# Macaron transformer layer on eight cores: second-LN rows asked for later, weight loads ranked ahead, some transfers moved to GpSimd's queue

### What is the reference?

```python
x = x + 0.5 * ffn(layernorm(x))                  # shared expert (+ routed experts by prob)
x = x + attn_block(layernorm(x))
x = x + 0.5 * ffn(layernorm(x))

def attn_block(tokens):                          # 16 heads, causal-by-head mask, distance bias
    x = layernorm(tokens + attention(tokens), ln1_g, ln1_b)
    y = relu(x @ W1 + b1) @ W2 + b2              # W1 1024 x 4096
    return layernorm(y + x, ln2_g, ln2_b)        # the second LN

def ffn(xf):
    out_shared = square(relu(xf @ Ws1)) @ Ws2    # Ws1 1024 x 512
    prob = trunc(top-2 softmax weights)          # zero unless a weight is exactly 1
    ...
    return out_shared + out_routed
```

### What was edited?

It changes the planner's ranks and predecessors, and moves the issue of three kinds of transfer from `sync_main` to `pool_main`, with the same waits and the same shapes. The first `x1_again` now stands behind the last output-projection product of block 0 in the plan; the lateness assumed for those of block 3 is 10 us. Weight issues of `s1`, `s2` and of the first three `w1` pieces of blocks 1 to 3 get smaller ranks.

```diff
-                self.op(("out", b, tt), {"SP": 1.7}, [("moe_out", b, tt, 0), ("moe_out", b, tt, 1)], 2, late=2.0)
-        self.op(("xn3_store", b), {"SP": 3.5}, [("l3_tr", b, 3)], 6, late=4.0)
+                self.op(("out", b, tt), {"POOL": 1.7}, [("moe_out", b, tt, 0), ("moe_out", b, tt, 1)],
+                        10 if b == 2 else 2, late=2.0)
+        self.op(("xn3_store", b), {"POOL": 3.5}, [("l3_tr", b, 3)], 20 if b == 2 else 6, late=4.0)
...
             if b == 3:
-                self.op(("x1_again", b, tt), {"SP": 1.8}, [("scores", 510), ("x1_again", 2, 3)], 60, late=4.0)
+                self.op(("x1_again", b, tt), {"SP": 1.8}, [("scores", 510), ("x1_again", 2, 3)], 60, late=10.0)
             else:
-                more = [("z", b, tt - 1)] if tt else [("out", b - 1, 2)] if b else [("bo", 2)]
+                more = [("z", b, tt - 1)] if tt else [("out", b - 1, 2)] if b else [("bo", 2), ("wo_row", 0, 3, 1)]
...
-                self.op(("z_load", b, tt), {"SP": 1.8}, [("z_store", b, tt)] + more, 3, late=2.2)
+                self.op(("z_load", b, tt), {"POOL": 1.8}, [("z_store", b, tt)] + more, 3, late=2.2)
...
             o = self.op(("issue", name), {"POOL" if name[0] == "Wq1" else "SP": 3.2}, behind,
-                        {"wo": 1, "ga": 3, "s1": 5, "s2": 5}.get(name[0], 8))
+                        {"wo": 1, "ga": 3, "s1": 2, "s2": 3}.get(
+                            name[0], 2 if name[0] == "w1" and name[1] and name[2] < 3 else 8))
...
# sync_main: the branches "z_load", "xn3_store" and "out" are removed
# pool_main, after the weight copies:
+    for st in P.steps:
+        kind = st[0]
+        if P.where[st] != "POOL":
+            continue
+        if kind == "z_load":
...
+            po.dma_start(K.zt(b, tt), K.z_d[128 * i:128 * i + 128, :]).then_inc(S.d_out[tt], 16)
+        elif kind == "xn3_store":
...
+            po.dma_start(as8(K.xn3_d)[:, :, 512 * b:512 * b + 512], as8(K.xn3t(b))).then_inc(S.d_xn3, 16)
+        elif kind == "out":
...
+            po.dma_start(K.out_d[128 * i:128 * i + 128, :], K.zt(b, tt)).then_inc(S.d_out[tt], 16)
```

### What does the profiler show before the change?

One profiled execution on the slowest core, in us unless ns is written; L12 is line 12 of the kernel. 1 busy time (PEld: TensorE's weight loads), 2 busy tenths in 40 slices (PEclk: granted clock), 3 DMA queues, 4 the chain that ended last, 5 costly groups with the idle time before them and its releaser, 6 DMA issues.

```text
span 1351.3 us, 21244 instructions; the slowest of 8 cores (1338.7 to 1351.3 us)
## 1 busy us (share of the span) xinstructions
PE 1237.7 (92%) x6612; PEld 518.4 (38%) x6612; DVE 829.5 (61%) x1377; ACT 765.3 (57%) x1071; POOL 36.0 (3%) x66
## 2 busy tenths in 40 slices
PE   3989899999969999999799999997999999859995
PEld 1444333333323433333245333333443333346443
DVE  5865146655739755569886545799664558751055
ACT  4765367677736766665567656656575565212222
POOL 1010110000000000000000000000000000000000
PEclk9999899999979999999899999999999999979998
DMA  9967789999994322326962132286522224994434
GB/s 230 243 190 172 120 101 138 135 116 140 123 173 133 106 71 83 113 76 184 265 216 91 67 129 98 71 275 198 190 98 98 94 95 148 281 286 159 171 105 148
DMA packets 119299, 200.27 MB, mean 148 GB/s; under 512 B 55934, under 2 KB 93828, under 8 KB 108296
## 3 DMA queue, kind: packets, MB, share of 16 engines
q1 hardware_dynamic: 90760, 169.35, 40.5%
q0 software_dynamic: 28416, 29.41, 19.1%
HBM read 185.15 MB, written 51.38 MB: 175 GB/s over the span
## 4 chain that ended last, share of the span: by engine, by line
PE 75%; DMA 8%; DVE 6%; issue 5%; ACT 3%; SPq 1%; DVEq 0%; ACTq 0%; POOL 0%; POOLq 0%
PE PS L1078 16%; PE PS L1158 15%; PE PS L1142 15%; PE PS L1064 9%; PE PS L1099 7%; PE PS L925 4%; PE PS L1122 2%; DMA bo<-XT 2%; DMA VV<-Ws 2%; PE PS L1199 1%; ACT EB L1704 1%; DMA RG<-wcWo 1%; PE PS L1175 1%; PE PS L970 1%; PE PS L949 1%
## 5 line engine op out<-in xcount | busy, mean ns | idle before, releaser
L1704 ACT ACTIVATE EB<-PS 128x1024 bf16<-128x1024 f32 x512 | 498.8, 1020 | 277.7 <-PE PS L1064 266.5
L1421 DVE TENSOR_TENSOR EB<-EB,DP 128x1024 bf16<-128x1024 bf16 x512 | 347.4, 687 | 221.5 <-ACT EB L1704 220.0
L1078 PE MATMUL PS<-EB,VV 128*128 128x512 bf16 x1024 | 301.2, 383 | 17.0 <-DVE EB L1421 14.5
L1142 PE MATMUL PS<-HT,RG 128*128 128x256 bf16 (+1 forms) x1408 | 251.2, 323 | 14.9 <-DMA RG<-wcW 11.5
L1158 PE MATMUL PS<-RG,H 128*128 128x512 bf16 x1024 | 246.1, 379 | 0.0
L1142 PEld LDWEIGHTS PS<-HT,RG 128*128 128x128 bf16 x1408 | 135.5, 98 | 120.3 <-issue 30.1
L1064 PE MATMUL PS<-QP,KT 64*128 64x512 bf16 x1024 | 155.6, 381 | 9.5 <-ACT EB L1704 8.9
L1158 PEld LDWEIGHTS PS<-RG,H 128*128 128x128 bf16 x1024 | 97.9, 98 | 128.8 <-issue 15.2
L1078 PEld LDWEIGHTS PS<-EB,VV 128*128 128x128 bf16 x1024 | 73.5, 97 | 177.5 <-issue 157.8
L1743 ACT ACTIVATE H<-PS,sm 128x256 bf16<-128x256 f32 (+1 forms) x90 | 51.3, 570 | 95.2 <-PE PS L1142 88.8
L1496 DVE TENSOR_TENSOR Y<-PS,Y 128x512 f32<-128x512 f32 x64 | 44.1, 689 | 92.5 <-PE PS L1158 91.8
(11 more groups left out here) (149 smaller groups left out, 977.3 us busy)
## 6 DMA issues: line engine op xcount, KB each, us to landing
RG<-wcW SPq DMA_DIRECT2D x64, 1024.0 KB, 5.4
wcW<-W1a POOLq DMA_DIRECT2D x8, 1024.0 KB, 22.9
RG<-wcWo SPq DMA_DIRECT2D x8, 1024.0 KB, 7.4
wcW<-W2a POOLq DMA_DIRECT2D x8, 1024.0 KB, 19.1
Y<-x1sp SPq DMA_DIRECT2D x16, 512.0 KB, 6.1
RG<-wcS SPq DMA_DIRECT2D x8, 1024.0 KB, 7.8
XT<-x1sp SPq DMA_DIRECT2D x12, 512.0 KB, 5.6
zsp<-Y SPq DMA_DIRECT2D x12, 512.0 KB, 3.6
```

The costliest lines, as they stand in the source:

```text
L1078: m = te.matmul(K.bank(4 + hh), K.v_weights(uc, 2 * p + hh), K.eb(n)[:, 512 * hh:512 * hh + 512], start=uc == 0, stop=uc == 15, skip_group ...
L1142: m = te.matmul(K.bank(P.bank_of[key])[:, 0:nn], as8(K.slot(kk))[:, dc, 128 * fc:128 * fc + 128], K.HT[:, 512 * dc + lo:512 * dc + lo + nn ...
L1421: ve.tensor_tensor(eb3, eb3, dp, ALU.mult).then_inc(S.pm, 1)
L1704: sc.activation(K.eb(n), K.PS[:, 1024 * sl:1024 * sl + 1024], AF.Exp, bias=-12.0, scale=1.0).then_inc(S.exp, 1)
```

### How fast was the old version?

| what | value |
|---|---|
| median of 3 runs | 1354.47 us (1354.09 to 1356.55) |
| profiled execution, its time | 1352.88 us |
| its span | 1351.3 us on the slowest core (1338.7 to 1351.3) |
| TensorE matmul busy | 1237.7 us, 92% |
| VectorE / ScalarE / GpSimd busy | 829.5 / 765.3 / 36.0 us |
| chain that ended last | PE 75%, DMA 8%, DVE 6%, issue 5%, ACT 3% |
| SyncE's queue (q1) / GpSimd's queue (q0) | 169.35 MB / 29.41 MB |

### What happened to the run time?

New time over old: 1.0169, so slower.

The changed kernel is slower: 1378.39 us median (1373.03 to 1402.03) against 1354.28 us (1353.31 to 1356.55), a ratio of 1.0169 with the interval 1.0142 to 1.0196, or about 1377 us. Some medians here contain executions in which one die ran at a lower clock; the ratios leave those out, so the ratios are what is compared. The profiled execution took 1374.12 us.

What follows compares the result with a forecast made beforehand. The prediction took the order of TensorE's work (busy 92% of the span) as the bound where the change acts; 6.5 + 6 - 2 = 10.5 us gained, to 1344 us, range 1334 to 1355.

Steps and rivals of the forecast that it cites:

- later landings: Buffers waiting for stored results on GpSimd's queue, and the last result: transfers land later, 2 us lost.
- opposite case: Stores and read-back rows land some 5 us later in three blocks; TensorE waits 15 us; 1357 us, chance 0.12.
- first gain: Score product's wait for VectorE's multiply, behind second-LN rows: asking for them later gains 6.5 of 7.6 us.
- second gain: First layer of the last token block, waiting 11.5 us for a weight block: earlier issue gains 6 us.

### Why was the prediction wrong?

**The main cause.** Moving the results, the rows read back for the experts and the xn3 stores to GpSimd's queue costs 2.5% by itself; with that move taken out, the rest of the change is 0.65% faster than before (ratio 0.9935). Nearly all of the loss in the profiled executions is at one place, twice: the first half of the first layer behind the experts of block 0 and block 1 grew from 57 and 58 us to 68 and 69, 22 us in all, because VectorE stands in its fixed order before an addition whose rows have not been read back (two waits, 15.9 us on core 0), and TensorE behind it. After the wait TensorE ran at a granted clock of 0.50 for some 4 us.

**The step that failed.** The prediction took 2 us for "later landings" of the stores and rows on GpSimd's queue and of the last result. The move in fact took the time from a ratio of 0.9935 to 1.0169, some 32 us, so this term was off by about 30 of the 33 us by which the forecast missed. It was a price for the queue alone, and even that was more: the old order issued from GpSimd's queue costs 0.64%, some 9 us, with reads 1.1 us and result stores 0.5 us later to land (medians of the cores). And the queue is part of the planner's model: with these transfers off SyncE the plan made another order, put the weight loads ahead of the read into the buffer, and left 8.2 us from the store's issue to VectorE's addition where it had left 11.5. Store and load took 6.9 us before and 15.0 in the changed kernel (medians of the cores, first of the two places). The new order issued from SyncE's queue costs 0.91%, both together 2.5%. How the longer landing divides between the weight loads in the way and the rest stays open.

**What the opposite case had right.** It was named as TensorE waiting for stores and rows read back that land 5 us later in each of three blocks, 15 us of new waits, at 1357 us. The mechanism was this one, with waits of 7 to 8 us on core 0 in two blocks and a cost of 11 us each; the rows landed 4 us later (9.6 us from issue against 5.7, medians of the cores). It got 0.12 as its chance. The trace before gave reason for more: the buffer's store is already on the chain with 8.88 us, and of the 11.5 us between store and addition only 4.6 were to spare.

**The first gain was right.** Asking for the first second-LN rows later was counted as 6.5 of the 7.6 us wait. The first layer of block 0 began at 422 us instead of 429 (median of the cores), and it did so in every kernel with this part of the change, 422 or 423, and in none without it, 429 or 430.

**The second gain did not come.** The wait of 11.5 us for a weight block behind the last experts was counted as 6 us gained. From the end of the second layer of block 2 to the end of the next half it was 45 + 40 = 85 us before and 47 + 38 = 85 after; with the move taken out it was 43 + 40 = 83, so 2 of the 6 us. On core 0, TensorE's timeline of the changed kernel shows what became of it:

```profile
1189.36 4.54 PE L1201 MATMUL PS<-RG,H 128*128 128x512 bf16 x15 [3.84 <-DMA RG<-wcS]
...
1212.82 3.65 PE L1144 MATMUL PS<-HT,RG 128*128 128x256 bf16 x32 [2.44 <-DMA RG<-wcW]
1223.90 1.44 PE L1144 MATMUL PS<-HT,RG 128*128 128x256 bf16 x6 [7.43 <-DMA RG<-wcW]
```

One wait became three: for the second expert weights, for the same weight block, and 7.43 us for the one behind it, whose place in the ring is held by the layer norm's gains. That one was issued at 1213.65, after a transpose at 1209.93. The prediction had named this limit, and halved the gain for it; here nothing was left. That the rows for block 3 were still asked for in the same stretch (four loads issued between 1197 and 1216) may belong to it; this part was not tried alone.

**The end.** A later last store was foreseen without a size of its own; it is about 1 us here (6.1 us from VectorE's last operation to the end, 5.0 before, medians of the cores).

### What carries over to other kernels?

Where a planner or a static list sets the order, moving transfers to another queue is a change of the whole order: compare where the users of the buffers stand before pricing the queue. A buffer that is stored and then refilled has a round trip (from the store's issue to the landing of the new rows, 512 KB each way: 6.9 us in the kernel before, 15.0 in the changed one), and the order must have that much other work between its two uses. Give the model the landings under load, and look at what the new plan does elsewhere: with longer landings in the plan the waits were gone, but of the 21 us by which the change had lengthened the two expert stages and the two halves behind them, 16 were still lost, in the expert stages.

### What was not expected of the hardware?

In the same order of work, a transfer of 512 KB landed later through GpSimd's queue than through SyncE's, by 1.1 us (read, 6.8 against 5.7 us) and 0.5 us (store, 5.5 against 5.0; medians of the cores). A larger difference went with the read's place among the weight loads of 1 MB: through GpSimd's queue the read into `H` took 6.0 us at the first place where it was issued ahead of two of them, and 9.1 us where it was issued behind them; through SyncE's queue it took 3.9 us ahead of them and 7.9 us behind the first. On core 0 the DMA engines' share was 0.90 while VectorE waited for it.
